# Layer 3 Q/K/V: the turns of normed tokens use V's bank pair, and chunk 1 is turned in tile 0

## The edit

The two banks that the token turns go into are now V's. TensorE turns a chunk behind both halves of Q's products (j of 1) instead of between them, waiting for the copy of V of the tile before in place of VectorE's reading of the heads. V's products (j of 4) wait until the chunk has been scaled, where the first turn of the heads waited before. ScalarE scales the chunk behind its square of Q instead of at the start of the tile. Chunk 1 is treated in tile 0 instead of tile 2; VectorE's two instructions for its low part move to tile 0 with it.

```diff
--- before.py
+++ after.py
@@ -2488,13 +2488,14 @@
 def layer3_qkv(nc, sems, g, w, o, l2, norm):
 
     HD, W = 64, H * 64
-    OUT, LATER = {1: 2, 5: 3}, {2: 1, 7: 2, 11: 3}
+    OUT, LATER = {1: 2, 5: 3}, {0: 1, 7: 2, 11: 3}
     with Stage(nc, sems, "l3qkv") as s:
         X, wp, ident = g["X"], (g["w3hi"], g["w3lo"]), g["ident"]
         tb = s.ps("turns", (P, W))
         sumb = [s.ps(f"{n}_sum", (P, W)) for n in ("q", "k", "v")]
         heps = s.sb("head_eps", [P, 1])
-        nt = norm.attach(s, g["gain3"], g["shift3"], ident, [tb[:, kf * C:(kf + 1) * C] for kf in range(KF)], heps)
+        nt = norm.attach(s, g["gain3"], g["shift3"], ident, [sumb[2][:, kf * C:(kf + 1) * C] for kf in range(KF)],
+                         heps)
         qk = s.sb("qk", [P, 2, 2 * W])
         hi, lo = s.sb("hi", [P, 2, W], F32R), s.sb("lo", [P, 2, W], F32R)
         spare = g["V2"][:, :, :, :].rearrange("p n t d -> p (n t d)")
@@ -2562,6 +2563,8 @@
                             pe.wait_ge(squared, (tt - 1) * 2 + i + 1)
                         else:
                             pe.wait_ge(vc, tt)
+                    if j == 4 and tt in LATER:
+                        nt.wait_ready(pe, LATER[tt])
                     for kf in range(KF):
                         if tt == 0 and j == 0:
                             pe.wait_ge(nt.split, kf + 1)
@@ -2571,15 +2574,14 @@
                                            start=kf == 0 and p_ == 0, stop=kf == KF - 1 and p_ == 2)
                     if half:
                         mm.then_inc(sums if i < 2 else vs, 1)
-                    if j == 0 and tt in LATER:
-                        pe.wait_ge(fulls, 2 * (tt - 1))
+                    if j == 1 and tt in LATER:
+                        if tt >= 1:
+                            pe.wait_ge(vc, tt)
                         nt.pe_turn(pe, LATER[tt])
                     if j == 1 and tt in OUT:
                         pe.wait_ge(vc, tt)
                         l2.pe_out(pe, OUT[tt], sumb[2], 0, TC)
                     if tt >= 1 and j == 3:
-                        if tt in LATER:
-                            nt.wait_ready(pe, LATER[tt])
                         turn(tt - 1, 0)
                         if tt in OUT:
                             pe.wait_ge(l2.added, (OUT[tt] + 1) * TC)
@@ -2599,10 +2601,6 @@
                 act.activation(hi[:, i, :], full[:, i, :], ACT.Copy).then_inc(his, 1)
 
             for tt in range(T):
-                if tt in LATER:
-                    if LATER[tt] >= 2:
-                        act.wait_ge(vs, (LATER[tt] - 1) * TC)
-                    nt.act_scale(act, LATER[tt])
                 if tt >= 2:
                     act.wait_ge(normed, tt - 1)
                 for i in range(2):
@@ -2611,6 +2609,10 @@
                     if tt >= 1 and i == 0:
                         act.wait_ge(inverse, tt)
                     act.activation(sq[:, i * W:(i + 1) * W], sumb[i][:, :], ACT.Square).then_inc(squared, 1)
+                    if i == 0 and tt in LATER:
+                        if LATER[tt] >= 2:
+                            act.wait_ge(vs, (LATER[tt] - 1) * TC)
+                        nt.act_scale(act, LATER[tt])
                 if tt >= 1:
                     round_hi(tt - 1, 0)
                 act.wait_ge(vs, tt + 1)
```

## The program it belongs to

```python
h = _ln(x, ln1_g, ln1_b) + shift            # x: (2, 1024, 256), each token normed
qkv = (h @ Wqkv.T).reshape(b, n, 3, H, HD)  # H, HD = 16, 64
q = _ln(qkv[:, :, 0].transpose(0, 2, 1, 3), qn_g, qn_b)   # each head normed
k = _ln(qkv[:, :, 1].transpose(0, 2, 1, 3), kn_g, kn_b)
v = qkv[:, :, 2].transpose(0, 2, 1, 3)
```

## Where the time went without the edit

| what | value |
|---|---|
| time, median of 3 runs | 1924.94 us (1920.02 to 1927.59) |
| span of the profiled execution | 1917.0 us |
| mean granted TensorE clock | 0.946 of full speed |
| the stage, 876 to 1078 us: TensorE busy | 181.03 of 202.00 us |
| the same: VectorE, ScalarE, GpSimd busy | 156.47, 126.28, 105.11 us |

### Its profile

One profiled execution on the slowest core, in us unless ns is written; L12 is line 12 of the kernel. 1 busy time (PEld: TensorE's weight loads), 2 busy tenths in 40 slices (PEclk: granted clock), 3 DMA queues, 4 the chain that ended last, 5 costly groups with the idle time before them and its releaser, 6 DMA issues. The chain is left out here.

```text
span 1917.0 us, 37457 instructions
## 1 busy us (share of the span) xinstructions
PE 1760.7 (92%) x14461; PEld 1165.1 (61%) x14461; DVE 1443.5 (75%) x2470; ACT 1152.2 (60%) x2061; POOL 758.3 (40%) x674
## 2 busy tenths in 40 slices
PE   7998999898999999998989699999999999893697
PEld 5766589697533333346767455566666666492597
DVE  5666745754769999987887688788888888566795
ACT  3332333533158888876567577777777777533485
POOL 3465620364131402001565555554455445305143
PEclk9999999999759999999999899999999999996699
DMA  5001000201523211212669945455556655126363
GB/s 163 1 1 28 1 15 1 67 1 50 176 70 99 57 43 41 67 31 91 208 190 274 254 111 122 113 121 122 118 116 144 156 144 123 34 89 192 107 195 58
DMA packets 196193, 191.28 MB, mean 100 GB/s; under 512 B 64496, under 2 KB 154352, under 8 KB 195760
## 3 DMA queue, kind: packets, MB, share of 16 engines
q1 hardware_dynamic: 190768, 180.50, 35.2%
q0 software_dynamic: 3072, 4.20, 1.3%
q10 hardware_dynamic: 2176, 4.19, 0.6%
HBM read 121.20 MB, written 67.37 MB: 98 GB/s over the span
## 5 line engine op out<-in xcount | busy, mean ns | idle before, releaser
L1624 POOL TENSOR_SCALAR l3h_prob<-l3h_prob,l3h_inv 128x1024 f32<-128x1024 f32 x256 | 283.4, 1119 | 285.3 <-DVE l3h_inv L1584 285.3
L1824 DVE TENSOR_REDUCE l2h_nm<-l2h_rowb 128x1 f32<-128x1024 f32 x256 | 302.4, 1217 | 27.9 <-PE l2h_rowb L1756 27.4
L1577 DVE TENSOR_REDUCE l3h_nmax<-l3h_score 128x1 f32<-128x1024 f32 x256 | 309.3, 1213 | 12.7 <-PE l3h_score L1514 8.2
L1875 ACT ACTIVATE l2h_pT<-l2h_score 128x512 f32<-128x512 f32 x512 | 273.8, 597 | 56.4 <-PE l2h_score L1772 38.1
L1607 ACT ACTIVATE l3h_prob<-l3h_score,l3h_nmax 128x1024 f32<-128x1024 f32 x256 | 282.3, 1112 | 2.9 <-DVE l3h_nmax L1577 2.7
L1539 PE MATMUL l3h_out<-l3h_pT,l3h_vs 128*64 128x512 f32 x1024 | 247.3, 604 | 0.8 <-ACT l3h_osb L1600 0.8
L1569 DVE COPY l3h_pT<-l3h_ring 128x512 f32<-128x512 f32 x256 | 175.5, 686 | 96.3 <-PE l3h_ring L1527 96.3
L1571 ACT ACTIVATE l3h_pT<-l3h_ring 128x512 f32<-128x512 f32 x256 | 154.0, 602 | 140.0 <-PE l3h_ring L1527 140.0
L1527 PEld LDWEIGHTS l3h_ring<-ident,l3h_prob 64*128 64x128 f32 x4096 | 158.9, 138 | 127.1 <-POOL l3h_prob L1624 111.5
L1527 PE MATMUL l3h_ring<-ident,l3h_prob 64*128 64x64 f32 x4096 | 176.2, 225 | 9.7 <-POOL l3h_prob L1624 8.0
L1786 PE MATMUL l2h_out<-l2h_pT,l2h_vs 128*32 128x256 f32 (+1 forms) x1792 | 163.0, 438 | 0.0
(11 more groups left out here) (482 smaller groups left out, 4201.3 us busy)
## 6 DMA issues: line engine op xcount, KB each, us to landing
q3first<-l_q SPq DMA_DIRECT2D x64, 256.0 KB, 4.5
l3h_Q<-l_q SPq DMA_DIRECT2D x64, 256.0 KB, 4.4
l_q<-l3qkv_hi SPq DMA_DIRECT2D x16, 512.0 KB, 5.2
l_q<-l3qkv_lo SPq DMA_DIRECT2D x16, 512.0 KB, 4.6
l_k<-l3qkv_hi SPq DMA_DIRECT2D x16, 512.0 KB, 4.2
l_k<-l3qkv_lo SPq DMA_DIRECT2D x16, 512.0 KB, 3.4
k3first<-l_k SPq DMA_DIRECT2D x64, 128.0 KB, 4.5
l3h_vs<-l_v SPq DMA_DIRECT2D x32, 256.0 KB, 2.9
```

The costliest lines, as they stand in the source:

```text
L1577: dve.tensor_reduce(self.nmax[:, g % 4:g % 4 + 1], self.score[g % 2][:, :], AX.X, ALU.max, negate=True).then_inc(self.maxes, 1)
L1624: pool.tensor_scalar(self.prob[:, q, :], self.prob[:, q, :], self.inv[:, q:q + 1], self.vscale, ALU.mult, ALU.mult).then_inc(self.scaled, 1)
L1824: dve.tensor_reduce(self.nm[:, mr % 2, at:at + 1], self.rowb[h][:, :], AX.X, ALU.max, negate=True).then_inc(self.maxes, 1)
L1875: act.activation(self.pT[:, g % 4, h, c * C:(c + 1) * C], self.score[v % 3][:, :], ACT.Exp).then_inc(self.exps, 1)
```

## Expected

TensorE was taken to run nearly without pause and carry the path through a stage of about 200 us; 1.6 + 2.0 + 0.4 + 1 = 5 us off 1924.9 gave 1919.9 us, range 1913.5 to 1925.5.

## On the chip

The edit hardly moved the run time (-0.49%).

| kernel | median, us | runs | ratio to before, 95% interval |
|---|---|---|---|
| before | 1924.62 (1918.72 to 1928.30) | 8 | |
| changed | 1916.43 (1911.50 to 1918.72) | 8 | 0.9951 [0.9934, 0.9968] |

The changed kernel is faster by 0.49%, between 6.2 and 12.7 us of 1924.62; the medians differ by 8.2 us. The predicted 1919.9 us was 3.5 us too high, and the gain larger than the 5 us of the forecast; the measured time lies inside the forecast range, 1913.5 to 1925.5 us, and the change just inside the half per cent.

What follows compares the result with a forecast made beforehand.

Steps and rivals of the forecast that it cites:

- Chunk 1: Moved from tile 2 to tile 0: 1.6 us won net of the 1.2 us lost in tile 0.
- tiles 7 and 8: Forecast for tile 7: 2.0 us won, the 2.71 us wait gone less V's wait of about 0.7 us.
- The wait ahead of the token turn: TensorE's wait for VectorE's reading of the heads, 2.71 us in tile 7 and 1.15 in tile 11, goes.
- The clock: Tile 3's stretch, granted clock 0.88: if it stays up without the pause, 1 us more, an estimate.
- the pause of tile 3: TensorE's wait of 2.81 us in tile 3 goes, as x-normed for that tile comes earlier.
- V's new wait: V's products wait for ScalarE's four scalings, costing TensorE about 0.7 us each in tiles 7 and 11.
- V's wait in tile 0: Scalings end near 890.9, TensorE wants V at 889.7 behind the turn: about 1.2 us lost.
- The strongest rival of the forecast: Scalings between Q and K delay K's squares and VectorE's sums, TensorE waits as long again: about 1928 us; no separate chance.

Runs made afterwards that it cites:

- second trace: The changed kernel as it is, run again on one chip beside the kernel before: 1916.36 us, ratio 0.9957.

## Afterwards

### Why the prediction was right in its direction, and where its sum was off

The forecast was a gain of 5 us, to 1919.9 us. The wait that it named went, and its removal made the gain, but the sum lacked two terms, the second pause and the clock in tiles 7 and 8. That it came within 3.5 us is in part luck, as errors of both signs cancelled.

Main cause: in the kernel before, the turn of token chunk 2 in tile 7 shared its banks with the turns of heads, so TensorE stood still for 2.71 us behind the first half of Q's products until VectorE had read the heads. The changed kernel has no such pause. Put back alone, that one wait (with its like in tile 11) lengthened the stage from 191.68 us (190.48 in a second trace) to 197.80 us, as against 197.70 us before, and the kernel from 1916.36 to 1924.30 us on one chip.

- **The wait ahead of the token turn goes: right.** It was 2.71 us in tile 7 and 1.15 us in tile 11, and is 0 in both.
- **Its follow-up in tile 8: missed.** The sum had no term for it. Before, the pause delayed the turns of heads of tile 7, through them VectorE, and so VectorE's low part of chunk 2, for which TensorE stood a second time, 2.71 us at the start of tile 8. With the first pause gone the second went too; with the first put back alone, the second was back at 2.71 us. Most of its length was a collision: ahead of the low part VectorE centres the tokens of chunk 3, which took 3.79 us where GpSimd's subtraction fell into it (from 979.49 us, for 2.40), and 1.67 us after the change, where GpSimd came later. The difference, 2.12 us, is most of the 2.71: without it the second pause would have been 0.6 us, an estimate from these rows. With the first pause put back the centring took 3.79 us again. GpSimd came later after the change as ScalarE, busy with the scalings and K, rounded the heads late: GpSimd started 5.27 us behind the start of VectorE's reading of the heads instead of 2.58. That last link is read from the rows; no run changes it by itself.
- **The clock: mis-sized.** The prediction allowed 1 us for it, behind the pause of tile 3 only. A tile without pause or token turn takes 10.12 us from one first turn of heads to the next. Before, the stretch into tile 7 took 15.47: 10.12 + 0.80 for the token turn + 2.71 of pause leaves 1.84 us. The stretch into tile 8 took 14.63: 10.12 + 2.71 leaves 1.80 us. Both show products starting 0.43 us apart behind the pause instead of 0.23, at a mean granted clock of 0.89 and 0.88, that is, partly at the lower of its two levels, 1.2 of 2.4 GHz. A pause of 2.7 us so cost about 4.5.
- **V's new wait: right in kind, too small in tile 7.** Predicted 0.7, measured 2.56 us (2.57 in the second trace). 0.7 us can hold only if ScalarE copies Q soon after its sum is there; but the program has ScalarE round the heads of K that were turned in tile 6 first, and this waits for VectorE. Q's products were done near 969.0 us, that rounding began at 970.32, Q's copy at 971.47, the first scaling at 973.28. In one trace 1.4 us at a low clock came on top, in the other none. In tile 11 the wait was 1.11 us against 0.7 predicted.
- **So tiles 7 and 8 brought 4.7 us (6.1 in the second trace), not 2.0.** That is where the sum failed most, by terms that partly cancel: the second pause and the clock were left out, and V's wait was put too low. Tile 11 brought 0.2 us against 0.4.
- **Chunk 1: the pause of tile 3 went as said and V's wait in tile 0 was 1.01 us for 1.2 predicted; the 1 us hoped for from the clock in tile 3 did not stay.** By tile 1 the changed kernel was 3.05 us behind: 0.80 for the turn, 1.01 for V's wait, 0.9 from Q's products, and the rest in small delays. The 0.9 us is most likely chance: Q's products took 5.34 us here and 4.44 before, where the clock rose earlier. They took 5.31 us, and the kernel was 0.81 us behind, in the variant with chunk 1 back in tile 2, which does the same as before up to there but for the banks. Then 0.86 us came back in tile 2 and 2.88 in tile 3. In tile 4 VectorE was the limit still, and its pause grew from 0.55 to 1.98 us; this ate what the clock had given. By tile 6 the net was 0.66 us, or some 1.5 without that chance; predicted were 1.6, and 1 more from the clock. Moved alone, with banks and order as before, chunk 1 was worth 1.9 us of the stage, as there V had no wait in tile 0: the kernel took 1921.17 us against 1926.66, a ratio of 0.9983 with an interval that just reaches 1.
- **The strongest rival of the forecast, that the scalings delay K's squares and through them VectorE's sums, so that TensorE waits as long again: its size came once, its path not.** TensorE waited 2.56 us in tile 7 for 2.71 taken away, but for the scalings themselves; the turns of heads of tile 8, which hang on VectorE's sums, had no wait, and the old pause had come twice.

What stays open: the stage explains 6.0 to 7.2 us, and the intervals of the two measured ratios go from 3.9 to 12.9 us, with centres of 9.4 and 8.3. The three variants too gained 1.3 to 2.3 us more by their ratios than their stages show, so part of this likely lies in the one trace of before. It has a span of 1917.0 us for a kernel with a median of 1924.6, and its clock rose early in tile 0, which is worth the 0.8 to 0.9 us named above. Outside the stage, where all the kernels do the same work, the six traces took from 1718.3 to 1724.0 us, so one trace of each can't settle it. Nor is it shown how much the banks, the place of the turn and ScalarE's order each give; only the wait was put back alone.

### What to carry to other kernels

A wait of TensorE for a bank that two kinds of work share is worth more than its length if a later wait hangs on the work behind it and if the clock falls behind the pause: here 2.71 us taken away gave 4.7 to 6.1 us, and that net of a new wait of 2.56 us. Before pricing the removal of a pause, follow its next consumers through one more tile, with what they will collide with when they come at another time (here VectorE's centring and GpSimd's subtraction, 2.12 us), and measure a whole undisturbed tile against the disturbed ones, for the difference holds pause, follow-up and clock together. And where work is put "behind" an instruction of another engine, go through that engine's program order from its last busy row, since a wait standing in front of it (here ScalarE's rounding, which waits for VectorE) delays the work as well.

### What the runs showed of the hardware

- A VectorE instruction that takes two SBUF tensors (the low part, 128x512) takes 0.68 or 0.69 us by itself (all eight of the changed kernel), two of them in a row 1.28, 0.64 each. In tile 2 two of them took 3.28 us before, and 3.47 us with chunk 1 put back there. Before, GpSimd's subtraction had started at 915.22 us, 0.27 us ahead of them, and took 2.40 us, so it ended at 917.62, and 917.62 + 2 x 0.64 = 918.9, close to the end at 918.77. Four instructions of another kind with two SBUF tensors, the centring in tile 7, took 3.79 us where GpSimd's subtraction fell into them and 1.67 us where it didn't. The sum of squares, one SBUF input, was not held up beside the same instruction of GpSimd (2.25 us, start 919.31, GpSimd from 919.04). The Trainium skill, "SBUF — State Buffer", section "SBUF: two separate sides", says that VectorE with two SBUF inputs and GpSimd, where it reads SBUF too, take a shared pair of ports as an exclusive lock, the later one blocked for the whole instruction of the other. These rows agree.
- Whether the clock falls behind a pause differed between two executions of the same kernel: after 2.56 us of waiting in tile 7 it was 0.88 over the stretch, after 2.57 us in the other trace 1.00, a difference of 1.4 us. Behind a pause of 1.97 us in tile 4 it fell in the variant with chunk 1 back in tile 2 (products 0.43 us apart), and behind 1.98 us at the same place of the changed kernel it didn't. The Trainium skill, "TensorE: Matmul & The Clock Gate", section "Part 1: The HAM clock gate (the "warmup" mystery)", says that the same kernel shows another number of slow matmuls, counted at its start, from run to run; these traces, behind pauses in its middle, agree.
